# The last residual: added by VectorE from a second load, or added into y by accumulating DMAs

## The diff under test

Depthwise writes x3 into the output tensor y, in y's own layout; the internal tensor goes. The last stage loads its x_in from y. The residual load and the add are gone: VectorE writes a times f into a new double-buffered tile o, and GpSimd's four stores of a step carry `accum_op=ALU.add`, so that they add o to what y holds. One load of x_in becomes four, one for each quarter.

```diff
 depthwise_phase, ScalarE's queue
-    dst = bass.AP(x3.tensor, b * (C * HW) + (8 * s + 2 * j) * W, [[QR * W, C], [C * QR * W, Q], [1, 512]])
+    dst = bass.AP(x3.tensor, b * (C * HW) + (8 * s + 2 * j) * W, [[HW, C], [QR * W, Q], [1, 512]])
 gate_attention_phase, load on SyncE
-    sp.dma_start(x_in[:, :], x3[n.b()].rearrange("q c n -> (q c) n")[:, n.k * AE:(n.k + 1) * AE]).then_inc(x_full, 16)
+    for q in range(Q):
+        sp.dma_start(x_in[C * q:C * q + C, :],
+                     bass.AP(x3.tensor, n.b() * (C * HW) + (q * QR + n.k * RA) * W, [[HW, C], [1, AE]])).then_inc(x_full, 16)
 SyncE
-    def fetch_residual(m):
-        if m.after(2):
-            wait_alone(sp, y_out[m.r % 2], m.uses(2) * 64, sp_passed)
-        for j in range(4):
-            sp.dma_start(x_res[C * j:C * j + C, m.r % 2, :, :], by_quarter(x3, m.b(), m.k, j)).then_inc(res_full[m.r % 2], 16)
 GpSimd
-    pool.wait_ge(done, m.count())
+    pool.wait_ge(scaled, m.count())
     for j in range(4):
-        pool.dma_start(natural(y, m.b(), m.k, j), x_res[C * j:C * j + C, m.r % 2, :, :]).then_inc(y_out[m.r % 2], 16)
+        pool.dma_start(natural(x3, m.b(), m.k, j), o[C * j:C * j + C, m.r % 2, :, :],
+                       accum_op=ALU.add).then_inc(y_out[m.r % 2], 16)
 VectorE, apply
-    dve.tensor_tensor(fm, flat(a[:, :, :]), fm, ALU.mult).then_inc(scaled, 1)
-    dve.wait_ge(scaled, m.count())
-    dve.wait_ge(res_full[m.r % 2], m.uses(2) * 64 + 64)
-    dve.tensor_tensor(x, x, fm, ALU.add).then_inc(done, 1)
+    if m.after(2):
+        dve.wait_ge(y_out[m.r % 2], m.uses(2) * 64)
+    dve.tensor_tensor(flat(o[:, m.r % 2, :, :]), flat(a[:, :, :]), flat(f[:, m.r % FR, :, :]), ALU.mult).then_inc(scaled, 1)
 program (x3 is now y)
-    depthwise_phase(nc, top, NB, x2, kern, shift, mean, io, x3, mv)
-    gate_attention_phase(nc, top, NB, x3, io, t, norm, maps, y)
+    depthwise_phase(nc, top, NB, x2, kern, shift, mean, io, y, mv)
+    gate_attention_phase(nc, top, NB, y, io, t, norm, maps)
```

More of the change, by code:

```diff
@@ L1223, with gate_attention_phase @@
 NA = QR // RA
-def gate_attention_phase(nc, top, NB, x3, io, t, norm, maps, y):
+def gate_attention_phase(nc, top, NB, x3, io, t, norm, maps):
     FR, XR, IM = 12, 2, 3
@@ L1251, in gate_attention_phase @@
         f, fresh = sb("f", [P, FR, Q, 512]), sb("fresh", [P, 2, Q, 512])
-        x_res, a = sb("x_res", [P, 2, Q, 512]), sb("a", [P, Q, 512])
+        o, a = sb("o", [P, 2, Q, 512]), sb("a", [P, Q, 512])
         rows = sb("rows", [P, 2, RA, MW])
@@ L1265, in gate_attention_phase @@
         x_full = sem("x_full")
-        r_full, res_full, y_out = ([sem(f"{n}{i}") for i in range(2)] for n in ("r_full", "res_full", "y_out"))
+        r_full, y_out = ([sem(f"{n}{i}") for i in range(2)] for n in ("r_full", "y_out"))
         ca_out = [sem(f"ca_out{i}") for i in range(2)]
@@ L1269, in gate_attention_phase @@
         mixed, f_ready, f_kept, turned, maxed, ca_ready = sem("mixed"), sem("f_ready"), sem("f_kept"), sem("turned"), sem("maxed"), sem("ca_ready")
-        mapped, conved, att, scaled, done = sem("mapped"), sem("conved"), sem("att"), sem("scaled"), sem("done")
+        mapped, conved, att, scaled = sem("mapped"), sem("conved"), sem("att"), sem("scaled")
         flat = lambda v: v.rearrange("p q n -> p (q n)")
         natural = lambda v, b, k, j: bass.AP(v.tensor, b * (C * HW) + (k * RA + 2 * j) * W, [[HW, C], [QR * W, Q], [1, 512]])
-        by_quarter = lambda v, b, k, j: bass.AP(v.tensor, b * (C * HW) + (k * RA + 2 * j) * W, [[QR * W, C], [C * QR * W, Q], [1, 512]])
         class At:
@@ L1372, in step @@
                         fetch_rows(at(10))
-                    if at(11).live:
-                        fetch_residual(at(11))
                 for r in range(2):
@@ L1490, in normalise @@
                         act.wait_ge(coef_ready, n.b() + 1)
-                    act.wait_ge(x_full, n.count() * 16)
+                    act.wait_ge(x_full, n.count() * 64)
                     if n.after(XR):
@@ L1517, in step @@
                         if n.after(FR):
-                            act.wait_ge(done, n.count(FR))
+                            act.wait_ge(scaled, n.count(FR))
                         act.activation(flat(f[:, n.r % FR, :, :]), flat(fresh[:, n.r % 2, :, :]), ACT.Copy).then_inc(f_kept, 1)
@@ L1586, in apply @@
                 def apply(m):
-                    fm, x = flat(f[:, m.r % FR, :, :]), flat(x_res[:, m.r % 2, :, :])
                     dve.wait_ge(att, m.count())
                     dve.wait_ge(f_kept, m.count())
-                    dve.tensor_tensor(fm, flat(a[:, :, :]), fm, ALU.mult).then_inc(scaled, 1)
-                    dve.wait_ge(scaled, m.count())
-                    dve.wait_ge(res_full[m.r % 2], m.uses(2) * 64 + 64)
-                    dve.tensor_tensor(x, x, fm, ALU.add).then_inc(done, 1)
+                    if m.after(2):
+                        dve.wait_ge(y_out[m.r % 2], m.uses(2) * 64)
+                    dve.tensor_tensor(flat(o[:, m.r % 2, :, :]), flat(a[:, :, :]), flat(f[:, m.r % FR, :, :]), ALU.mult).then_inc(scaled, 1)
                 def step(at):
@@ L1619, in program @@
     x2 = x2_all[W:W + NB * C * HW].rearrange("(b c h w) -> b c h w", c=C, h=H, w=W)
-    x3 = dram("x3", (NB, Q, C, QR * W))
     with ExitStack() as top:
```

## The computation

```python
x = x + L0(_gn(x))            # spectral convolution
x = x + L1(_gn(x))            # four directional scans
x = x + L2(_gn(x))            # depthwise 3x3, kernels drawn from the image: this sum is x3
x = x + L3(_gn(x))            # the output y = x3 + L3(_gn(x3))

def L3(x):
    xb = x.reshape(B, C, hn, 2, wn, 2)
    m, a = jnp.max(xb, axis=(3, 5)), jnp.mean(xb, axis=(3, 5))
    gate = sigmoid((m + a) * mlp_w + 2.0 * mlp_b)
    product = (xb * gate[:, :, :, None, :, None]).reshape(B, C, H, W)
    f = conv1x1(concat([product, x], 1), conv_w) + conv_b
    cm, ca = f.max(axis=1, keepdims=True), f.mean(axis=1, keepdims=True)
    att = conv7x7(concat([cm, ca], 1), convout_w) + convout_b
    return sigmoid(att) * f
```

## The kernel as it stood

| | us |
|---|---|
| median of the timed runs | 10,431.33 |
| the profiled execution, its own time | 10,430.13 |
| its span | 10,428.5 |
| TensorE matmuls busy | 8,597.5 (82%) |
| VectorE busy | 8,119.3 (78%) |
| ScalarE busy | 3,960.2 (38%) |
| GpSimd busy | 392.1 (4%) |
| stretch 9400 to 9900: TensorE, VectorE, ScalarE busy, of 500 | 401.71, 370.89, 250.89 |
| the same stretch: granted TensorE clock, share of the DMA engines | 0.92, 0.87 |
| stretch 7300 to 7900 (depthwise): TensorE busy, of 600 | 585.56 |
| the same stretch: granted TensorE clock, share of the DMA engines | 1.00, 0.98 |

### Its profile

One profiled execution on the slowest core, in us unless ns is written; L12 is line 12 of the kernel. 1 busy time (PEld: TensorE's weight loads), 2 busy tenths in 40 slices (PEclk: granted clock), 3 DMA queues, 4 the chain that ended last, 5 costly groups with the idle time before them and its releaser, 6 DMA issues. The chain is left out here.

```text
span 10428.5 us, 231394 instructions
## 1 busy us (share of the span) xinstructions
PE 8597.5 (82%) x94534; PEld 4317.5 (41%) x94534; DVE 8119.3 (78%) x8233; ACT 3960.2 (38%) x3404; POOL 392.1 (4%) x661
## 2 busy tenths in 40 slices
PE   8788858888888886888888888799996788888787
PEld 4453323333333332333333333366664344444443
DVE  7557759999999997999999999622223677777774
ACT  4310004444444443444444444322222455455452
POOL 0001110000000000000000000000000011111111
PEclk9889979999999998999999999999998899889998
DMA  9779987778888875444444444499996688888888
GB/s 325 239 213 352 349 240 204 224 214 225 232 223 212 233 209 199 153 153 152 151 151 153 152 154 151 138 242 241 241 242 169 154 207 209 205 205 206 204 212 182
DMA packets 1685247, 2170.22 MB, mean 208 GB/s; under 512 B 703444, under 2 KB 1326231, under 8 KB 1659415
## 3 DMA queue, kind: packets, MB, share of 16 engines
q1 hardware_dynamic: 1463574, 1617.72, 60.9%
q0 software_dynamic: 77568, 277.40, 7.6%
q10 hardware_dynamic: 143872, 272.68, 7.2%
HBM read 1473.85 MB, written 693.64 MB: 208 GB/s over the span
## 5 line engine op out<-in xcount | busy, mean ns | idle before, releaser
L699 PE MATMUL ve_ps<-ve_S,held_w_dir 128*128 128x512 f32 x2048 | 1145.2, 643 | 494.0 <-DVE ve_S L685 489.8
L1189 PE MATMUL dw_ps<-dw_tile,dw_diag 32*32 32x512 f32 x36864 | 1220.5, 598 | 44.7 <-DVE dw_tile L1136 21.7
L674 DVE TENSOR_TENSOR_SCAN ve_S<-ve_gate,ve_xn 128x1024 f32<-128x1024 f32 x512 | 1145.4, 2279 | 74.2 <-DMA ve_gate<-gates 46.5
L674 DVE TENSOR_TENSOR_SCAN ho_S<-ho_gate,ho_xn 128x1024 f32<-128x1024 f32 x512 | 1143.7, 2275 | 69.5 <-ACT ho_xn L919 46.6
L680 DVE TENSOR_TENSOR_SCAN ho_M<-ho_gate,ho_S 128x1024 f32<-128x1024 f32 x512 | 1145.3, 2279 | 0.7
L680 DVE TENSOR_TENSOR_SCAN ve_M<-ve_gate,ve_S 128x1024 f32<-128x1024 f32 x512 | 1145.3, 2279 | 0.0
L700 PE MATMUL ve_ps<-ve_M,held_w_neg 128*128 128x512 f32 x2048 | 1114.1, 627 | 0.0
L1452 PE MATMUL ga_ps<-ga_rows,ga_w_att 32*32 32x512 f32 x28672 | 1019.7, 615 | 74.2 <-DMA ga_rows<-maps 39.5
L699 PE MATMUL ho_ps<-ho_S,held_w_dir 128*128 128x512 f32 x2048 | 1050.0, 594 | 0.0
L700 PE MATMUL ho_ps<-ho_M,held_w_neg 128*128 128x512 f32 x2048 | 1048.0, 593 | 0.0
L1189 PEld LDWEIGHTS dw_ps<-dw_tile,dw_diag 32*32 32x32 f32 x36864 | 830.3, 103 | 434.0 <-issue 181.4
(11 more groups left out here) (174 smaller groups left out, 10179.3 us busy)
## 6 DMA issues: line engine op xcount, KB each, us to landing
ve_gate<-gates SPq DMA_DIRECT2D x518, 512.0 KB, 5.3
dw_tile<-x SPq DMA_DIRECT2D x480, 320.0 KB, 6.0
sp_xin<-x SPq DMA_DIRECT2D x128, 1024.0 KB
iv_xin<-x SPq DMA_DIRECT2D x128, 1024.0 KB, 15.5
x<-iv_xin POOLq DMA_DIRECT2D x128, 1024.0 KB, 9.4
ve_img<-x SPq DMA_DIRECT2D x64, 2048.0 KB
pb<-ve_img SPq DMA_DIRECT2D x64, 2048.0 KB
ho_x_in<-x SPq DMA_DIRECT2D x256, 512.0 KB, 5.2
```

Source lines behind the costliest of these rows:

```text
L674: dve.tensor_tensor_scan(flat(S[:, d, :], r), flat(gate[d], r), flat(xn, r), 0.0, ALU.mult, ALU.add).then_inc(step, 1)
L699: nc.tensor.matmul(out, w_pos[:, first + d, :], S[:, d, e], start=(d == 0 and extra is None), stop=False)
L1189: last = nc.tensor.matmul(ps[C * j:C * j + C, u, q, :].rearrange("p (r w) -> p r w", w=W), diag[C * q:C * q + C, tap, :], tile[C * q:C * q ...
```

## On the chip

The kernel now needs 2.6% less time.

The changed kernel takes 10,160.15 us (median of 4 runs, 10,143.2 to 10,164.27) against 10,429.38 us of the kernel before (4 runs on the same chip). The ratio is 0.9736, 95% interval 0.972 to 0.9753: 269 us less. That is a larger gain than the predicted range allowed (10,190 at its low end).

What follows compares the result with a forecast made beforehand. TensorE and ScalarE alternating over one accumulator bind at 16.0 us, DMA nearly full at 15.3; with 0.4 for collisions, 16.4 against 17.7 us a step. 115 x 1.3 = 150 us less: 10,280 us, between 10,190 and 10,580.

Steps and rivals of the forecast that it cites:

- The main cause: Last stage: VectorE's add waits 4.1 us a step for the residual load, delaying the pooling; the change removes this wait.
- the sum of the new cycle: Last stage, TensorE and ScalarE alternating over the accumulator: mix 3.9, eviction 1.97, convolution 7.63, sigmoid 1.95, gaps about 0.5; 16.0 us.
- Half of the sigmoid's wait: The next step's mix waits 2.9 us a step for the attention sigmoid; half was taken as VectorE's doing.
- The base: Last stage before the change: 79 attention steps fill 1400 us, 17.7 us each.
- The DMA terms: DMA engines carry 15.3 us a step; the residual load is about 4, which the accumulating store gives back.
- The store three times as dear: Accumulating store of 9.6 us in place of 3.2: step some 18.7 us, kernel 10,545 us; slower had chance 0.30.
- The collisions: Last stage, DMA engines nearly full with 15.3 us in a step of 16: priced at 0.4 us a step.
- the forecast of 1.3 us a step: Gain of each attention step in the last stage: 115 x 1.3 = 150 us less.
- The add's own 2.29 us: VectorE's add in the last stage takes 2.29 us a step, counted with its wait as delaying the pooling.
- The two traffic effects: Last stage DMA: removing the residual load saves about 4 us a step; the accumulating store's read gives the same back.

## Review

### Why the prediction was right in its direction and wrong in its size

**The main cause** was named, but it was given only a part of its weight. VectorE's add waited 4.3 us a step for a residual load that SyncE issued behind four saves of the maps, and everything of the next step hung on VectorE. This made a cycle through SyncE's queue that spans two steps: the steps alternated between about 15 and 19 us, where seven of eight take 14.55 us in the changed kernel. With that load issued one step earlier, and the add, the loads and the plain stores all left in, the kernel took 10,177.54 us: 249 of the change's 269 us.

**Why so much for a wait.** Two things followed from it, per step, read from the traces before and after over 8700 to 9950 us: TensorE's wait for the attention sigmoid fell from 2.91 to 1.13 us (-1.8), and the mix came faster, 2.61 instead of 3.49 us as ScalarE sees it (-0.9). Against them the convolution's rows came later (+0.3), which is the accumulating stores' doing: with plain stores in the changed kernel it is 0.33 us a step, as before (0.37), and not 0.71. That is -2.3, unrounded, of the measured -2.5 us a step (17.93 to 15.43).

**The step that failed** is the sum of the new cycle: mix 3.9, eviction 1.97, convolution 7.63, sigmoid 1.95 and gaps 0.5, 16.0 us. In the changed kernel seven of eight steps take 14.55 us: the mix is evicted 2.51 us after it starts, and the other terms hold (1.97, 7.65 and 1.97, with gaps of 0.45). So the mix was the term that was sized wrong, by 1.4 us. The 3.9 us were read from a step in which TensorE had stood idle for 3.29 us before the mix and then ran it at a granted clock of 0.61; the next mix, after 1.99 us of idle time, ran faster:

```profile
9405.49 2.02 PE L1406 MATMUL ga_ps<-ga_xn,ga_w_mix 32*32 32x512 f32 x32 [3.29 <-ACT ga_a L1534]
...
9422.21 1.15 PE L1406 MATMUL ga_ps<-ga_xn,ga_w_mix 32*32 32x512 f32 x32 [1.99 <-ACT ga_a L1534]
```

Granted clock (the column before the DMA share) in these two mixes of the kernel before, and then in one of the changed kernel that followed 1.21 us of idle time:

```profile
9405.50:9409.20 3.70, 3.70 (x66) 1.28 (x67) 2.81 (x3) 0.00 (x0) 0.00 (x0) 0.61 1.03 232
9422.30:9424.80 2.50, 2.50 (x67) 1.07 (x67) 2.50 (x2) 0.08 (x1) 0.00 (x0) 1.00 0.89 200
```

```profile
9408.30:9410.50 2.20, 2.20 (x64) 0.79 (x64) 2.20 (x2) 0.00 (x0) 0.00 (x0) 1.00 0.84 184
```

So the slow mix was itself a result of the wait that the change takes away, and it was carried into the cycle as if it belonged to the work. With the wait gone and nothing else changed (the load issued one step earlier) the mix matmuls took 620 ns instead of 814. The mean that ScalarE waited for the mix before was 3.49 us, so a part of the error, 0.4 us, was the choice of the step. With VectorE's wait kept but one pass of VectorE fewer, the idle time before one mix was 4.78 us, and the clock in that mix is the lower of the two levels, 1.2 GHz:

```profile
9408.30:9412.20 3.90, 3.90 (x64) 0.98 (x64) 0.55 (x1) 0.00 (x0) 0.00 (x0) 0.50 1.04 207
```

The page "TensorE: Matmul & The Clock Gate" of the Trainium skill, in its Part 1 on the HAM clock gate, gives 1.2 GHz for the cold engine and 2.4 GHz for the warm one; the granted 0.50 and 1.00 agree.

**Half of the sigmoid's wait** of 2.9 us a step was put down to VectorE. It was more: 1.8 of 2.9 went. The forecast's sum didn't use this figure.

**The base** of 17.7 us a step came from a stretch, 8900 to 10,300 us, that reaches into the end of the stage, where the mixes run out: it has 79 adds but 77 mixes. Over 8700 to 9950 us a step takes 17.9. This is small.

**The DMA terms** were right in kind. The residual load was priced at 4 us a step; taking it out of the kernel with the early load lightened its queue by 4.1 us. The accumulating store was to cost 4 us more than the plain one: by the traces of the changed kernel and of the kernel before it is 6.9 against 3.1 us, and against plain stores in the changed kernel itself, 6.9 against 4.2. "Collectives: The Full Stack" of the Trainium skill (The bandwidth ceiling) says of the collective ReduceScatter that its add needs two source reads, both on one read ring, where the copy of AllGather needs one, and that it moves at about half the rate, 1.93 times slower in its measurement. That is another kind of transfer; the accumulating store here takes 2.2 times the time of the stores before and 1.65 times that of the plain stores in the changed kernel, and no run here shows how it reads inside. The store three times as dear, which was to make the kernel slower, didn't come.

**The collisions** on nearly full DMA engines were priced at 0.4 us in every step. The mean does stand 0.9 us above the cycle (15.43 against 14.55), but not in this way: with the engines at 0.93 seven of eight steps take the bare 14.55 us, and the first step of each image takes 20.3 to 23.0 us, as the convolution waits for rows that are loaded only when all maps of the image are saved. This step wasn't in the forecast at all; that its term was of the same order is luck. The errors have opposite signs: the cycle 1.45 us too long, what comes on top of it 0.5 us too cheap, the base 0.2 too short; together they turn the forecast of 1.3 us a step into 2.5. (115 steps of 2.5 us would be 288 us; the stage became 274 us shorter, so the steps at its ends gained less.)

**The add's own 2.29 us** were counted among the delays. With one of VectorE's two passes taken out and the load left where it was, the kernel took 10,438.18 us, 1.0009 times the kernel before: nothing. That pass stood ahead of the load's arrival; what a pass behind it costs while the load is late was not tried. With the wait out of the way it is little: with the add in and no residual load the kernel took 10,096.74 us, and the changed kernel with plain stores, without the add, 10,085.35.

**The two traffic effects** nearly cancel, as was expected. The load's absence is worth 81 us (10,177.54 against 10,096.74 us with the add in both), and accumulating costs about 68 us. Early load 249, plus 81, less 68, plus 11 for everything else that differs between the kernel without the load and the changed kernel with plain stores (10,096.74 and 10,085.35 us, whose intervals overlap) gives 273. Each term is a difference of neighbouring kernels, so the sum has to come out near the measured 269 and proves nothing; what it tells is the sizes. The earlier issue alone brings nine tenths of the gain, and the intervals of the two ratios (0.975 to 0.9782 and 0.972 to 0.9753) just overlap.

### What to carry to other kernels

When an in-order engine waits for a transfer, look at what stands ahead of that transfer in its queue before lightening the traffic: issuing the load a step earlier was worth 2.3% here. Take a stage's bound from instructions that run undisturbed; a duration read beside an idle gap may hold the very cost that the change removes. Look at single steps before reading a mean as a cost of every step: here the DMA engines were 0.93 busy and seven of eight steps didn't feel it. Accumulating into memory is a trade: it saved a load worth 81 us and cost 68 us.

### What the runs showed of the hardware that was not expected

- The read of an accumulating transfer isn't in the byte counts. The page after has

```profile
HBM read 1339.63 MB, written 693.64 MB: 200 GB/s over the span
```

  and before it was 1473.85 MB: 134 MB less, which is the residual load (512 transfers of 256 KB). The stores have to read y now, as the result holds the sum, but the read count doesn't hold it: with plain stores in the changed kernel, which read nothing, it is 1339.63 MB as well. The GB/s understate the work: 171 at 0.93 busy with the accumulating stores, 175 at 0.80 with plain ones.
- GpSimd spends 1238 ns on the issue of an accumulating transfer and 532 ns on a plain one of the same size in the same kernel (8700 to 9950 us), and its queue has 110,336 packets after against 77,568: 64 more for each of 512 transfers. The longer issue isn't seen to hold anything up here, as GpSimd waited for VectorE most of the time (960.7 of the 1300 us from 8700 to 10,000).
- With plain stores and the same bytes a step, the changed kernel kept the engines at 0.80 and the kernel before without its residual load at 0.71 (175 and 174 GB/s). The two differ in the layout of x3, in x_in being loaded in four parts, in loads and stores going to one tensor, and in the add, which only the second has. Which of these it is was not tried; together they moved the time by 11 us, and the intervals overlap.
